# Second attention pass of layer three: the scatters of a round ahead of the scale of its rows on GpSimd

## The diff under test

In a round of this pass GpSimd issues the eight scatters first, as soon as the rows are written (`p_oi`, `p_y`), and only then waits for the statistics and computes the scale and the shift. The operations, the buffers and the programs of the other engines stay. In layers one and two nothing differs, since the scale is computed in layer three alone.

```diff
--- before.py
+++ after.py
@@ -956,6 +956,8 @@
                     s = rr % 2
                     if inside(i) and m == 0:
                         record_ends(i, s, h)
+                    if inside(i - 1):
+                        p2_scatter(i - 1, 1 - s)
                     if inside(i - 1) and m == M - 1:
                         pool.wait_ge(p_mv, i)
                         pool.sem_inc(s_gate, 1)
@@ -964,8 +966,6 @@
                         pool.tensor_tensor(bRS[:, 1, :], bRS[:, 0, :], mhalf[:, 0:U], ALU.pow).then_inc(p_rs, 1)
                         pool.wait_ge(p_rs, i)
                         pool.tensor_tensor(bNR[:, :], bRS[:, 1, :], bNG[:, :], ALU.mult).then_inc(p_nr, 1)
-                    if inside(i - 1):
-                        p2_scatter(i - 1, 1 - s)
 
                 if m == 0:
                     pool.wait_ge(z_v, 1)
```

## What the kernel has to compute

```python
def _gat_conv(x, src, dst, W, a_src, a_dst, b, n_nodes):
    h = x @ W
    ...
    alpha = w / (denom[dst] + EPS)
    out = jax.ops.segment_sum(alpha[:, None] * h[src], dst, num_segments=n_nodes)
    return out + b
...
for m in range(Ws.shape[0]):
    x = x + jax.nn.sigmoid(_gat_conv(x, src, dst, Ws[m], att_src[m], att_dst[m], bias[m], n))
...
h = jnp.maximum(_layernorm(x, axis=-1), 0.0)
x = x + _L0_gnn_ref(h, edge_index, L0_gnn_Ws, ...)
h = jnp.maximum(_layernorm(x, axis=-1), 0.0)
x = x + _L1_gnn_ref(h, edge_index, edge_attr_16, 0, 1, ...)
```

## The kernel as it stood

| | before |
|---|---|
| median of three runs | 10446.17 us (10436.99 to 10451.7) |
| profiled execution, own time | 10435.31 us |
| span of its trace | 10433.9 us |
| busy in the whole span: PE / DVE / ACT / POOL | 7347.3 / 5053.4 / 4204.4 / 6393.7 us |
| second pass of layer three, about 4318 to 5055 us: PE / DVE / ACT / POOL busy | 511.92 / 501.90 / 366.92 / 497.49 us |

### Profiler output for the unedited kernel

The page is one execution under the profiler, slowest core; times in us unless marked ns, Lnnn a source line. Parts: engine busy times, 40 slices in busy tenths (PEclk is TensorE's granted clock), DMA queues, the critical chain, the costliest instruction groups (busy, mean ns, idle before and its releaser), DMA issues.

```text
span 10433.9 us, 166587 instructions
## 1 busy us (share of the span) xinstructions
PE 7347.3 (70%) x38956; PEld 5254.7 (50%) x38956; DVE 5053.4 (48%) x21687; ACT 4204.4 (40%) x8737; POOL 6393.7 (61%) x6508
## 2 busy tenths in 40 slices
PE   5666666687007820477455549999998999998999
PEld 3333333476007720366333337676665776665666
DVE  5666666698458842567433334443222232222444
ACT  5666666443003410254333335664113554112444
POOL 5666666477775777566777767701666741666750
PEclk8777777798558965688666669998668998667999
DMA  4555555476664555555455558854336875336997
GB/s 146 176 173 178 175 171 177 147 200 172 213 212 146 179 173 198 168 170 171 129 175 173 166 185 268 267 181 150 115 117 207 276 247 168 117 117 214 324 300 244
DMA packets 1504521, 1952.60 MB, mean 187 GB/s; under 512 B 225291, under 2 KB 956601, under 8 KB 1497979
## 3 DMA queue, kind: packets, MB, share of 16 engines
q1 hardware_dynamic: 1277908, 1482.13, 43.3%
q0 software_dynamic: 196784, 388.68, 12.8%
q10 hardware_dynamic: 29558, 79.29, 2.2%
HBM read 1042.90 MB, written 939.92 MB: 190 GB/s over the span
## 4 chain that ended last, share of the span: by engine, by line
PE 28%; POOL 15%; issue 9%; DVE 6%; DMA 5%; ACT 4%; SPq 1%; DVEq 0%; POOLq 0%; ACTq 0%
PE ps L1537 9%; PE ps L1524 8%; POOL aT L1005 7%; POOL hRB L990 4%; POOL bXs L917 3%; PE ps L1496 2%; PE ps L1525 2%; PE ps L1476 2%; DMA eET<-eaT_d 2%; PE ps L1495 2%; PE ps L1514 2%; DMA aT<-x_d,hGI 1%; ACT bSW L1126 1%; POOL bRS L964 1%; DVE bTH L2122 1%
## 5 line engine op out<-in xcount | busy, mean ns | idle before, releaser
L1005 POOL DMA_INDIRECT aT<-x_d,hGI x784 | 846.9, 1080 | 1227.4 <-DMA x_d<-aH 765.4
L1037 POOL DMA_INDIRECT agg_d<-aYG,fOI x1176 | 1199.9, 1020 | 467.5 <-issue 327.8
L1524 PE MATMUL ps<-aS,W1X 128*128 128x512 f32 x2352 | 1214.7, 597 | 46.0 <-DMA eET<-eaT_d 45.2
L1225 ACT ACTIVATE aT<-ps,BNT,BNS 128x512 f32<-128x512 f32 x1176 | 903.9, 774 | 646.4 <-PE ps L1525 628.8
L1537 PE MATMUL ps<-W,aT 128*128 128x128 f32 x9408 | 1108.4, 276 | 37.9 <-ACT aS L1219 37.9
L1284 PE MATMUL ps<-aT,W 128*128 128x512 f32 x1176 | 831.2, 813 | 397.4 <-DVE aT L1703 397.3
L1537 PEld LDWEIGHTS ps<-W,aT 128*128 128x128 f32 x9408 | 1073.5, 192 | 61.9 <-ACT aS L1219 58.7
L1476 PE MATMUL ps<-aT,hLM 128*9 128x128 f32 (+1 forms) x2352 | 534.4, 418 | 666.7 <-DMA aT<-gc_d,hGI 553.0
L917 POOL DMA_INDIRECT bXs<-x_d,bGI x784 | 791.7, 1010 | 251.0 <-issue 228.7
L1476 PEld LDWEIGHTS ps<-aT,hLM 128*9 128x9 f32 x2352 | 298.5, 132 | 875.9 <-issue 568.7
L1703 DVE TENSOR_TENSOR aT<-aT,aS 128x512 f32<-128x512 f32 x588 | 394.9, 686 | 525.4 <-ACT aS L1092 525.3
(11 more groups left out here) (356 smaller groups left out, 17319.9 us busy)
## 6 DMA issues: line engine op xcount, KB each, us to landing
x_d<-aO SPq DMA_DIRECT2D x392, 256.0 KB
x_d<-aH SPq DMA_DIRECT2D x392, 256.0 KB
msg_d<-bXs SPq DMA_DIRECT2D x147, 512.0 KB, 2.7
bXs<-msg_d SPq DMA_DIRECT2D x147, 512.0 KB
bXd<-skey_d ACTq DMA_DIRECT2D x147, 512.0 KB, 3.8
aX<-y_d SPq DMA_DIRECT2D x292, 256.0 KB
agg_d<-zeros SPq DMA_DIRECT2D x197, 290.0 KB, 4.2
agg_d<-zeros SPq DMA_DIRECT2D x197, 256.0 KB, 3.6
```

The source lines that it names most:

```text
L1005: pool.indirect_dma_start(hX[:, s, u, 0:C], None, gin_in[m], bass.IndirectOffsetOnAxis(ap=hGI[:, s, u:u + 1], axis=0), bounds_check=n_last ...
L1037: pool.indirect_dma_start(agg_d[m], bass.IndirectOffsetOnAxis(ap=fOI[:, s, u:u + 1], axis=0), fS[:, s, u * AW[m]:(u + 1) * AW[m]], None, b ...
L1225: act.activation(eZ[:, k, h, :], ps[2 + 2 * k + h][:, :], ACT.Relu, bias=BNT[:, m, h:h + 1], scale=BNS[:, m, h:h + 1]).then_inc(e_zr, 1)
L1524: pe.matmul(z, W1X[:, m, h * P:(h + 1) * P], eHT[:, k, :], start=True, stop=False)
```

## A guess before measuring

The prediction took a closed loop through GpSimd, ScalarE and VectorE as the bound: the scatters lengthen each turn by 7.9 us to about 22.9, over 49 rounds 388 us, giving 10834 us, range 10795 to 10870.

## Measured

New time over old: 1.0372, so slower.

| | before | after |
|---|---|---|
| median | 10444.85 us (4 runs, 10436.99 to 10451.7) | 10833.44 us (4 runs, 10830.07 to 10836.58) |
| span of the profiled execution | 10433.9 us | 10835.1 us |
| ratio | | 1.0372 (95% interval 1.0354 to 1.039) |

The kernel is 388.6 us slower. The page of the changed kernel has the same number of instructions as before and the same work on every engine.

A forecast was written before the change was run, and what follows sets the result against it.

The forecast's parts named there:

- That the loop closes through ScalarE's program order: Layer three's second attention pass: ScalarE's normalisation waits for bNR ahead of copies, diagonals and sigmoids, closing a 14.94 us turn.
- The amount put into the loop: GpSimd, end of L2143 to next bNR: 13.1 us instead of 5.16, so a turn grows by 7.9 us.
- entry: GpSimd's step from the end of VectorE's rows (L2143) to the first scatter, put at about 0.65 us.
- The part that stays: From the end of bNR to the end of L2143: 9.86 us a turn, unchanged by the new order.
- The count: 49 rounds of 7.9 us make 388 us; the last term covers scale, normalisation and store behind the last scatters.
- The way to the other side: ScalarE's wait is slack and GpSimd's work sets the turn; 2 us idle vanish from 49 rounds, about 10348 us; faster: 0.02.

## Review

### Why the prediction was right

The main cause: GpSimd's scale of a round is a link of a closed loop over ScalarE, VectorE and GpSimd, and the change put the round's eight scatters, 10.04 us, into that loop ahead of the scale. ScalarE normalises a round, which needs the scale, in its program ahead of the copies, diagonals and sigmoids that the next rows need; those rows start the next scatters. A turn went from 14.94 to 22.99 us, and the pass has 49 rounds.

**That the loop closes through ScalarE's program order** was read from ScalarE's 7.35 us wait for the shift (bNR) in every round, and from the normalisation standing ahead of the sigmoids. It was right. With the scatters ahead of the scale and the normalisation moved behind the sigmoids (mean, scale and shift held twice) the kernel took 10402.84 us instead of 10833.44; the double buffers alone left it at 10847.44. With the normalisation moved, GpSimd's order was worth 9 us: 10393.41 us with the scale first.

**The amount put into the loop**: the prediction had 13.1 us from the end of the rows' sum to the next shift (entry 0.65, scatters 10.06, gap 0.1, scale 2.28) where 5.16 were before. Measured in one turn: 0.82 + 10.04 + 0.02 + 2.31 = 13.19 us. Only what goes beyond VectorE's statistics costs. These end 2.67 us after the rows' sum (4804.72 to 4807.39), and what GpSimd does in these 2.67 us, the entry included, is free. With four scatters ahead instead of eight a turn was 17.75 us and the kernel took 10576.74 us, so each further scatter costs its whole 1.3 us: (22.99 - 17.75) / 4 = 1.31 us a turn. The entry is the term that was furthest off: 0.65 us is what GpSimd takes behind its own scale, 0.82 what it takes when VectorE's rows release it.

The Trainium skill's page "Perfetto Trace Analysis", in its section on the DMA instruction of GpSimd, says that the profiler ends such an instruction when the last descriptor is generated, not when the data have moved. The trace agrees with the use made of it here: the scale starts 0.02 us after the last scatter's row ends (4815.58 to 4815.60), so it waits for the issue of the scatters alone and never for their landing.

**The part that stays**, from the shift over normalisation, copies, diagonals, sigmoids and sums to the rows, was taken as 9.86 us and measured 9.71.

**The count** was too simple, and two small misses cancelled. The prediction took 49 turns, each 7.9 us longer than before, and let the last stand for the end of the pass, where scale, normalisation and store now come behind the scatters. Measured, the last round costs 1.2 us more and not 7.9, because before the change the scatters stood behind the scale there, and they have only changed places. The 48 turns between the rounds grew by 387.9 / 48 = 8.08 us each, 0.15 more than the 7.93 of the sum, which brings back 7 us. In the traced executions the pass also starts 1.0 us earlier after the change (4320.4 to 4319.4). So the stage ends 387.9 + 1.2 - 1.0 = 388.1 us later (5056.02 to 5444.12) and the medians differ by 388.6 us, against 388 predicted. In the traced executions the part behind the pass takes 5377.9 us before and 5391.0 after. It was not changed, and the 13 us lie nearly all in where the traced executions stand among the others: the traced one of before took 10435.31 us, 9.5 below its median, and that of after 10836.58, 3.1 above.

**Part of the 0.15 us by which a turn was under-sized** is a pause. On every fourteenth round GpSimd stands 2.17 us between its first and second scatter. The changed kernel's rows:

```profile
4643.07 1.10 POOL L942 DMA_INDIRECT y_d<-bO,bOI  x1 [10.66 <-DVE bO L2143]
4646.34 0.98 POOL L942 DMA_INDIRECT y_d<-bO,bOI  x1 [2.17 <-issue]
```

It occurs in both kernels, three times in the pass (before the change at 4540.11, 4750.13 and 4960.17 us, which is 14 rounds apart). Before, it lay in the scatters beside the loop, and such a turn took 15.45 to 15.49 us against about 15.0 in the others; after, it took 24.86 to 24.88 against about 22.95. Three turns with 1.4 us more than before make 4 of the 7 us. The other 3 us, 0.06 a turn, are no more than what one turn differs from the next: turns alternate with the parity of the round, 14.90 and 15.02 us before, 22.90 and 23.01 after, and the sums above are read from one turn each, of 15.02 and of 22.90.

**The way to the other side**, that ScalarE's wait was slack and GpSimd's own work the bound (10348 us), did not come about with the change. It is what the kernel does once the normalisation is moved: 10402.84 us, GpSimd waiting for no other engine. It stays 55 us above. About 39 us of it, 0.8 us in each of 49 rounds, are GpSimd's own instructions, which are longer there: 10.8 us of them a turn where the changed kernel has 10.0.

**TensorE's clock** was granted at 0.84 of full speed in the pass before and 0.72 after, a mean of the levels 1.2 and 2.4 GHz. It is not the cause of the longer turn: it was 0.79 with four scatters ahead, and with the normalisation moved it rose to 0.89 while the scatters stayed ahead of the scale. The part of the turn that the change left alone was no longer at the lower clock, 9.71 us against 9.86. TensorE waited 11 us for VectorE's scan in every turn of the changed kernel.

### What to carry to other kernels

When an engine serves both a result that another engine waits for and work that nobody waits for, the awaited result goes first; what stands ahead of it costs its full issue time in each round, beyond the time for which the inputs are not ready. Look for the loop in the programs of the other engines: a wait in every round looks like slack, and it is a link of a loop where what follows it in the same program feeds the next rounds without a pause, as ScalarE's copies, diagonals and sigmoids do here. If the order that closes the loop can be moved (here the normalisation behind the sigmoids, with small double buffers), the bound becomes the busiest engine's own work, and the order on it hardly matters (9 us here, where it had been 389).

### What the hardware showed that was not expected

GpSimd's small instructions take longer beside VectorE's additions of two operands from the on-chip memory. In the changed kernel, where VectorE stands still during the scale, the reciprocal root (L966 there, 128x8) takes 1670 to 1671 ns in all 49 rounds. With the normalisation moved it reached 2718 ns in the same line, in a turn where it started 0.04 us after L2143, a 1.23 us addition of two such operands: 1.05 us longer. The scale's first instruction went from a median of 272 to 498 ns, 1317 at most. The Trainium skill's page "GPSIMD Engine Reference", in its key points, says that GpSimd shares its SBUF interfaces with VectorE and contends with instructions that have two SBUF inputs, and the rows agree.

It shows on scatters too, and only where they start at the wrong moment. In the kernel before, the pass has 392 scatters. Most take 0.97 us, ten take 1.37 to 1.67 us, and each of the ten overlaps L2143. One of them:

```profile
5024.38 1.22 DVE L2143 TENSOR_TENSOR aT<-aT,aX 128x1024 f32<-128x1024 f32 x1
5024.77 1.67 POOL L942 DMA_INDIRECT y_d<-bO,bOI  x1 [0.30 <-issue]
```

The seven scatters that start 0.39 to 0.52 us after L2143 began all end 2.06 to 2.07 us after its start, that is 0.84 us after its end: nearly the whole 0.97 us of a scatter comes behind the addition. Those that start up to 0.2 us ahead of L2143 take their usual 0.97, as the one at 4709.73 (addition from 4709.91). In the changed kernel, where VectorE's next addition waits for the loop, no scatter overlaps L2143 and none takes longer than 1.12 us.

The cause of the 2.17 us pause of GpSimd on every fourteenth round is open; no run here was made for it.
